# State-space stage of a three-layer block: the D term summed on TensorE, one gate multiply on VectorE, and the delta units on a grid of four states

## The chip, the cores and the metric

The kernel runs on one core of a Trainium2 chip. The metric is the device time of one execution in microseconds; the kernel before took 1893.08 us as the median of three runs (1889.43 to 1894.84). All data are 32-bit floats. The engines are named as the profile names them: PE is TensorE, PEld its weight loads, DVE VectorE, ACT ScalarE, POOL GpSimd, SP the queue that issues most transfers.

## The reference, cut to what matters

Three layers follow each other, each with a layer norm ahead and a residual around it: cross attention, a state-space layer (Mamba), and a mixture of experts. Only the middle one is touched.

```python
xc = silu(conv(x_e) + conv_b)                      # causal, 4 taps per channel
delta_r, Bmat, Cmat = split(xc @ W_x)              # 64, 16 and 16 columns
delta = softplus(delta_r @ W_dt + b_dt)
deltaA = exp(delta[..., None] * A)                 # 16 states per channel
deltaB_x = delta[..., None] * Bmat[:, :, None, :] * xc[..., None]
H[t] = deltaA[t] * H[t-1] + deltaB_x[t]            # the scan over 64 positions
y = einsum('bldn,bln->bld', H, Cmat) + xc * D[None, None, :]
y = y * silu(z)
return y @ W_out
```

There are 1024 tokens (16 sequences of 64), 512 model channels and 1024 inner channels.

## The kernel before

Channels lie on the 128 partitions, tokens along the free axis. The tokens are cut into NQ = 4 quarters of 256 tokens (4 sequences), the inner channels into JD = 8 groups (index `j`), and each group has N = 16 states (index `n`). A quarter therefore has 8 x 16 = 128 state steps, numbered T = 16j + n, and the stage has 512.

One state step (`step` on each engine) is a line of small 128x256 operations: ACT makes `dA` = exp(delta x A) (L1094); DVE makes the input term `bx` = dx x B (L1166, into a PSUM bank, called `bank_dx` in the rows) and scans (L1208, into `state`); POOL multiplies the state by C (L926, into `state_C`); PE adds that into the bank `bankY[j % 2]` by a matmul with the identity (L1007). ACT has three `dA` buffers, so it makes the `dA` of step T as soon as the scan of T-3 is over. `state_C` has four buffers. At n = 15 DVE makes `dx` = delta x xc for the next group (L1157).

While the steps of a quarter run, the next quarter is prepared, on the same engines. `quarters` writes the order by hand: for each T, first `slot(q, T)` of the quarter that is prepared, then `step(q - 1, j, n)`. So quarter 0 is prepared alone, the steps of quarters 0 to 2 have preparation between them, and those of quarter 3 have none. In a quarter's slots every 8 states (`UNIT`) carry one channel group of the input projection (L944 on PE, two times four matmuls), the convolution (ACT's products L1040 and L1045, POOL's additions L911), the tanh of both branches on ACT (L1051, L1057) and two gates on DVE (`gate_x` L1115, `gate_z` L1120, which writes `yz`). From T = 76 come x times W_x, and from T = D0 = 86 the delta units: every third state (`DUNIT` = 3) one group gets its matmul with W_dt on PE (L975), Abs and Relu on ACT (L1065, L1066, three slots later), Exp on ACT (L1070, one slot later), and three operations on DVE in the slots D0+6, D0+7, D0+8 (`log_rest`, L1130, L1133, L1136): u + 1 - 1, u minus that, and the addition of the result into delta. They keep what rounding 1 + u loses. At T = 117 ACT takes one logarithm over all eight groups (L1085, a table load ahead of it and another behind it), and at T = 123 and 124 DVE adds it (L1147).

When a group's 16 states are summed, `gate_y` works on it in the steps n = 5 and 6 of the next group: at n = 5 `gsum` (called y_sum in the rows) = xc x D + bankY (L1174), at n = 6 `yz` = gsum x 0.5 x yz (L1180). The factor 0.5 is there because `gate_z` writes twice the silu. The output projection of a finished quarter (`out_part`, L997, 16 matmuls of 512 columns, at T = 6, 10, ... 34 and 42 ... 70) and its addition (`add_out`, L1187) lie in the steps of the next quarter.

Every engine works through its own queue in order; they wait for each other through semaphores (`sc` for scans, `da_ok` for dA, `hc_ok` for state_C, `y_mm` for sums, `yo` for gated groups, `part_ok` for finished units).

## Time and profile before

| | us |
|---|---|
| median of three runs | 1893.08 |
| the profiled execution's own time | 1893.84 |
| its span | 1892.1 |
| state-space steps, first scan to last | 807.2 to 1383.6 |
| DVE busy in the whole span | 1384.1 |
| POOL busy | 543.9 |

The span runs from the first to the last instruction of one profiled execution. In the page, "idle before" is time in which an engine did nothing ahead of the operation named, and what ended it. Step times are read as the distance from one scan's start to the next: an operation that follows another directly starts about 0.08 us before the first is over, so durations alone add up to more than the time that passes.

### The profile page before, as it was taken

The numbers are of one execution on the slowest core, as the hardware profiler recorded it, in microseconds if no ns is written. First come the engines' busy times: TensorE is split into PE (matmuls) and PEld (weight loads), VectorE is DVE, ScalarE is ACT, GpSimd is POOL, SyncE is SP. The second block draws the span as 40 slices with busy tenths as digits, with TensorE's granted clock in tenths as the row PEclk, the third lists the DMA queues.
The fourth block names the chain that finished last, engine by engine and source line by source line (L and its number), as shares of the span: only waits on it lengthen the run. The fifth ranks groups of instructions, "written<-read, shape, count | busy, mean of one in ns | idle before, by whom it ended". The sixth has DMA issues, their size and how long they took to land. (4 is left out here: it accounts for less than half of the span.)

```text
span 1892.1 us, 26892 instructions
## 1 busy us (share of the span) xinstructions
PE 1680.0 (89%) x7634; PEld 1271.1 (67%) x7634; DVE 1384.1 (73%) x2411; ACT 1081.0 (57%) x1945; POOL 543.9 (29%) x705
## 2 busy tenths in 40 slices
PE   6899999999999986688799899878873999999996
PEld 4488888888888874465366457434352788888884
DVE  4255556555565562399999999999953899999995
ACT  2644444444444433666666566555522788888884
POOL 0200000000000002278688678667723011111011
PEclk9899999999999997799789879879975999999998
DMA  5000001000012004411211201200056076445112
GB/s 206 28 28 29 29 28 56 28 28 28 28 41 76 1 1 105 157 46 45 90 34 56 90 23 45 90 0 1 1 196 223 18 243 217 161 161 166 27 29 61
DMA packets 87568, 138.01 MB, mean 73 GB/s; under 512 B 11040, under 2 KB 43952, under 8 KB 87456
## 3 DMA queue, kind: packets, MB, share of 16 engines
q1 hardware_dynamic: 81840, 123.73, 19.2%
q0 software_dynamic: 5648, 13.37, 3.4%
q8 instruction: 31, 0.51, 0.1%
q14 instruction: 49, 0.40, 0.1%
HBM read 225.22 MB, written 20.92 MB: 130 GB/s over the span
## 5 line engine op out<-in xcount | busy, mean ns | idle before, releaser
L1007 PE MATMUL bankY<-state_C,ident 128*128 128x256 f32 x1024 | 363.9, 456 | 85.4 <-POOL state_C L926 82.4
L926 POOL TENSOR_TENSOR state_C<-state,BC_rows 128x256 f32<-128x256 f32 x512 | 389.8, 761 | 168.6 <-DVE state L1208 158.8
L1208 DVE TENSOR_TENSOR_SCAN state<-dA,bank_dx 128x256 f32<-128x256 f32 x512 | 345.0, 674 | 13.2 <-DVE bank_dx L1166 8.2
L1007 PEld LDWEIGHTS bankY<-state_C,ident 128*128 128x128 f32 x1024 | 188.3, 211 | 240.7 <-POOL state_C L926 194.3
L1094 ACT ACTIVATE dA<-delta,channel_params 128x252 f32<-128x252 f32 x512 | 248.3, 502 | 131.3 <-DVE state L1208 129.2
L661 DVE TENSOR_REDUCE neg_max<-bankS 128x1 f32<-128x512 f32 x128 | 88.3, 690 | 213.6 <-PE bankS L526 208.2
L1166 DVE TENSOR_TENSOR bank_dx<-bank_dx,BC_rows 128x256 f32<-128x256 f32 x512 | 210.7, 412 | 1.1
L262 PE MATMUL bankJ<-Wv_HL,ctxT_HL 128*128 128x512 f32 x768 | 195.1, 404 | 1.5 <-DVE ctxT_HL L275 1.5
L262 PE MATMUL bankJ<-ctxT_HL,Wk_HL 128*128 128x512 f32 x768 | 192.2, 399 | 0.0
L855 POOL DMA_DIRECT2D channel_params<-in_L_attn_A_log x1 | 0.9, 913 | 628.7 <-POOLq L491 628.7
L262 PEld LDWEIGHTS bankJ<-Wv_HL,ctxT_HL 128*128 128x128 f32 x768 | 144.4, 193 | 32.4 <-issue 1.9
L287 ACT ACTIVATE K_stacked<-bankJ,bk 64x512 fp32r<-64x512 f32 x128 | 87.3, 682 | 132.4 <-PE bankJ L262 130.8
L262 PEld LDWEIGHTS bankJ<-ctxT_HL,Wk_HL 128*128 128x128 f32 x768 | 139.6, 188 | 27.4
L610 ACT ACTIVATE prob<-bankS,neg_max 128x512 f32<-128x512 f32 x128 | 87.9, 687 | 94.9 <-DVE neg_max L661 93.7
L1569 PE MATMUL bankB<-weight_pieces_HL,slot_rowsT_HL 128*128 128x512 f32 x552 | 135.5, 402 | 7.0 <-DVE weight_pieces_HL L1684 7.0
L1591 PE MATMUL bankOut<-weight_pieces_HL,hiddenT_HL 128*128 128x512 f32 x552 | 134.7, 400 | 3.7 <-DVE weight_pieces_HL L1684 3.7
L544 PE MATMUL bankO<-V,probT 128*128 128x64 f32 x1024 | 130.0, 270 | 0.0
L1569 PE MATMUL bankA<-weight_pieces_HL,slot_rowsT_HL 128*128 128x512 f32 x552 | 128.9, 389 | 0.0
L544 PEld LDWEIGHTS bankO<-V,probT 128*128 128x128 f32 x1024 | 127.1, 194 | 1.3
L1569 PEld LDWEIGHTS bankB<-weight_pieces_HL,slot_rowsT_HL 128*128 128x128 f32 x552 | 104.9, 193 | 29.1 <-DVE weight_pieces_HL L1684 4.2
L1591 PEld LDWEIGHTS bankOut<-weight_pieces_HL,hiddenT_HL 128*128 128x128 f32 x552 | 101.5, 190 | 28.1 <-DVE weight_pieces_HL L1684 4.0
L1684 DVE TENSOR_TENSOR weight_pieces_HL<-Woe,weight_pieces_HL 128x1024 fp32r<-128x1024 f32 x92 | 108.2, 1218 | 16.4 <-ACT weight_pieces_HL L1622 16.4
(223 smaller groups left out, 2724.2 us busy)
## 6 DMA issues: line engine op xcount, KB each, us to landing
Ve<-in_L_ffn_V SPq DMA_DIRECT2D x25, 2048.0 KB
We<-in_L_ffn_W SPq DMA_DIRECT2D x25, 2048.0 KB
Woe<-in_L_ffn_W_out SPq DMA_DIRECT2D x25, 2048.0 KB
ctx_rows<-in_ctx SPq DMA_DIRECT2D x16, 1024.0 KB, 5.5
Win<-in_L_attn_W_in SPq DMA_DIRECT2D x64, 256.0 KB, 2.9
BC_rows<-bc_scratch SPq DMA_DIRECT2D x16, 1024.0 KB, 10.6
slot_rows_scratch<-zeros SPq DMA_DIRECT2D x23, 258.0 KB, 6.5
slot_rows<-slot_rows_scratch SPq DMA_DIRECT2D x23, 256.0 KB, 2.7
```

The lines of the kernel that those rows point to most:

```text
L262: mm = pe.matmul(bankJ[u % 2][:, :], lhs, rhs, start=(k == l == r == 0), stop=(k == KD - 1 and l == 1))
L544: mm = pe.matmul(bankO[:, u, :], probT[:, u % 2, k, :], V[:, b, k, 64 * u:64 * u + 64], start=(k == 0), stop=(k == KC - 1))
L610: act.activation(prob[:, u % 2, :], bankS[u % 2][:, :], ACT.Exp, bias=nmax[:, b, u:u + 1], accum_out=rsum[:, b, u:u + 1]).then_inc(s_exp, 1)
L661: dve.tensor_reduce(nmax[:, b, u:u + 1], bankS[u % 2][:, :], AX.X, ALU.max, negate=True).then_inc(s_max, 1)
L926: pl.tensor_tensor(hc[:, n % 4, :], hs[:, n % 4, :], BC[:, q % 2, 1, n, :], ALU.mult).then_inc(hc_ok, 1)
L1007: pe.matmul(bankY[j % 2][:, 0:QT], ident[:, :], hc[:, n % 4, :], start=(n == 0), stop=(n == N - 1)).then_inc(y_mm, 1)
L1094: act.activation(batches(dA[:, i % NA, :])[:, :, 1:S], batches(delta[:, q % 2, j, :])[:, :, 1:S], ACT.Exp, scale=chan[:, j, n:n + 1]).then ...
L1166: last["bx"][n] = c.count(dve.tensor_tensor(bx[i % NX], dx, BC[:, q % 2, 0, n, :], ALU.mult))
L1208: dve.tensor_tensor_scan(hs[:, n % 4, :], dA[:, i % NA, :], bx[i % NX], 0.0, ALU.mult, ALU.add).then_inc(sc, 1)
L1569: mm = pe.matmul(bank[h][:, :], xT[:, b, l, k, :], ring[:, k, r, 512 * h:512 * h + 512], start=(k == l == r == 0), stop=(k == KD - 1 and l ...
L1591: mm = pe.matmul(bankO[:, :], yT[:, l, j, :], ring[:, c, r, 512 * h:512 * h + 512], start=(j == l == r == 0), stop=(j == JF - 1 and l == 1))
L1684: dve.tensor_tensor(ring[:, k, 1, :], whole_piece(m, buf[m == O_], k), ring[:, k, 0, :], ALU.subtract).then_inc(lo, 1)
```

## The change

- `gate_y` becomes one multiply at n = 5, `yz` = bankY x yz. `gsum` is gone.
- The term xc x D is made by ACT (`scale_xc`, into a new tile `xc_D`), for each group in step n = 6 of the group before, and for the very first at the first step; PE adds it to `bankY` by one more identity matmul ahead of the group's first state.
- The factor 0.5 goes into `Wout`, which DVE halves once, in two operations of 128x2048, at T = 86 of the preparation of quarter 0; the output projection waits for that (`wo_ok`) instead of the load.
- In the delta units ACT makes 1 + u (`one_plus`, one slot behind Exp), DVE does (1 + u) - 1 - u in one operation at D0+6 and subtracts it from delta at D0+7. Units come every fourth state (`DUNIT` = 4), the logarithm at T = 122, and its additions at T = 125 and 126.

```diff
-            XDBL, XCP, D0, DUNIT, LOG, SUM = 76, 84, 86, 3, 117, 123
+            XDBL, XCP, D0, DUNIT, LOG, SUM = 76, 84, 86, 4, 122, 125
...
-                            pe.wait_ge(wo_in, 16)
+                            pe.wait_ge(wo_ok, 1)
...
                         if n == 0:
                             pe.wait_ge(yo, J + 1)
+                            pe.wait_ge(xD_ok, J + 1)
+                            pe.matmul(bankY[j % 2][:, 0:QT], ident[:, :], xD[:, :], start=True, stop=False)
...
+                    def scale_xc(q, j):
+
+                        if JD * q + j:
+                            act.wait_ge(y_mm, 4 + N * (JD * q + j - 1) + 1)
+                        act.wait_ge(xs, 2 + (JD * (q + 1) if j == 0 else JD * q + j + 1))
+                        act.activation(xD[:, :], xc[:, q % 2, j, :], ACT.Copy,
+                                       scale=chan[:, j, CD:CD + 1]).then_inc(xD_ok, 1)
+
+                    def one_plus(q, u, k):
+                        act.wait_ge(u_ok, JD * q + u + 1)
+                        act.wait_ge(part_ok, JD * q + u + 1)
+                        act.activation(spc[:, :], uq(q)[:, u, :], ACT.Identity, bias=1.0).then_inc(up_ok, 1)
...
+                        if i == 0:
+                            scale_xc(0, 0)
+                        if n == 6 and JD * q + j + 1 < JD * NQ:
+                            scale_xc(*divmod(JD * q + j + 1, JD))
...
                         if part == 0:
-                            dve.wait_ge(u_ok, U + 1)
-                            dve.wait_ge(part_ok, U + 1)
-                            last["rest"] = c.count(dve.tensor_scalar(spc[:, :], uu, 1.0, -1.0, ALU.add, ALU.add))
-                        elif part == 1:
-                            dve.wait_ge(chain, last["rest"])
-                            last["rest"] = c.count(dve.tensor_tensor(spc[:, :], uu, spc[:, :], ALU.subtract))
+                            dve.wait_ge(up_ok, U + 1)
+                            last["rest"] = c.count(dve.scalar_tensor_tensor(spc[:, :], spc[:, :], -1.0, uu,
+                                                                            ALU.add, ALU.subtract))
                         else:
                             dve.wait_ge(chain, last["rest"])
-                            dve.tensor_tensor(dl, dl, spc[:, :], ALU.add).then_inc(part_ok, 1)
+                            dve.tensor_tensor(dl, dl, spc[:, :], ALU.subtract).then_inc(part_ok, 1)
...
+                        if q == 0 and T == D0:
+                            dve.wait_ge(wo_in, 16)
+                            for h in range(2):
+                                w = Wout[:, JD // 2 * h:JD // 2 * (h + 1), :]
+                                c.count(dve.tensor_scalar(w, w, 0.5, None, ALU.mult))
+                            dve.wait_ge(chain, c.base + c.k)
+                            dve.sem_inc(wo_ok, 1)
...
-                    def gate_y(q, j, part):
-
-                        if part == 0:
-                            dve.wait_ge(y_mm, 4 + N * (JD * q + j + 1))
-                            dve.wait_ge(yo, 2 + JD * q + j)
-                            last["gate"] = c.count(dve.scalar_tensor_tensor(
-                                gsum[:, :], xc[:, q % 2, j, :], chan[:, j, CD:CD + 1], bankY[j % 2][:, 0:QT],
-                                ALU.mult, ALU.add))
-                        else:
-                            dve.wait_ge(chain, last["gate"])
-                            g = yz[:, q % NY, j, :]
-                            dve.scalar_tensor_tensor(g, gsum[:, :], 0.5, g, ALU.mult, ALU.mult).then_inc(yo, 1)
+                    def gate_y(q, j):
+
+                        dve.wait_ge(y_mm, 4 + N * (JD * q + j + 1))
+                        g = yz[:, q % NY, j, :]
+                        dve.tensor_tensor(g, bankY[j % 2][:, 0:QT], g, ALU.mult).then_inc(yo, 1)
...
-                        if i >= N and n in (5, 6):
-                            gate_y(*before, n - 5)
+                        if i >= N and n == 5:
+                            gate_y(*before)
```

How this moves instructions is seen in the order of the queues. The first place is VectorE in quarter 0, at n = 5 and 6 of a group with projection around it. Before, with the two halves of the gate (L1174, L1180), `gate_z` (L1120), scans (L1208) and input terms (L1166):

```order
L1208 SCALAR_TENSOR_TENSOR state<-dA,bank_dx 128x256
L1174 SCALAR_TENSOR_TENSOR y_sum<-xc,channel_params,bankY 128x256
L1166 TENSOR_TENSOR bank_dx<-bank_dx,BC_rows 128x256
L1208 SCALAR_TENSOR_TENSOR state<-dA,bank_dx 128x256
L1120 SCALAR_TENSOR_TENSOR yz<-tanh,bank_z 128x256
L1180 SCALAR_TENSOR_TENSOR yz<-y_sum,yz 128x256
L1166 TENSOR_TENSOR bank_dx<-bank_dx,BC_rows 128x256
L1208 SCALAR_TENSOR_TENSOR state<-dA,bank_dx 128x256
L1166 TENSOR_TENSOR bank_dx<-bank_dx,BC_rows 128x256
```

and in the changed kernel, where L1197 is the gate, L1140 is `gate_z`, L1225 the scan and L1190 the input term:

```order
L1225 SCALAR_TENSOR_TENSOR state<-dA,bank_dx 128x256
L1197 TENSOR_TENSOR yz<-bankY,yz 128x256
L1190 TENSOR_TENSOR bank_dx<-bank_dx,BC_rows 128x256
L1225 SCALAR_TENSOR_TENSOR state<-dA,bank_dx 128x256
L1140 SCALAR_TENSOR_TENSOR yz<-tanh,bank_z 128x256
L1190 TENSOR_TENSOR bank_dx<-bank_dx,BC_rows 128x256
L1225 SCALAR_TENSOR_TENSOR state<-dA,bank_dx 128x256
```

One operation stands at n = 5 and none at n = 6 but `gate_z`.

The second place is ScalarE around the logarithm, with preparation of quarter 1 in the steps of quarter 0. Before (L1094 is dA, L1065, L1066 and L1070 are a delta unit's Abs, Relu and Exp, L1085 the logarithm):

```order
L1065 ACTIVATE yz<-bank_dt,channel_params 128x256
L1066 ACTIVATE delta<-bank_dt,channel_params 128x256
L1094 ACTIVATE dA<-delta,channel_params 128x4x63
L1070 ACTIVATE yz<-yz 128x256
L1094 ACTIVATE dA<-delta,channel_params 128x4x63 x6
L1085 ACT_TABLE_LOAD
L1085 ACTIVATE yz<-yz 128x2048
L1094 ACT_TABLE_LOAD
L1094 ACTIVATE dA<-delta,channel_params 128x4x63 x19
```

and in the changed kernel (L1114 is dA, L1069, L1073 and L1086 a delta unit's Relu, Exp and 1 + u, L1080 is `scale_xc`, L1101 the logarithm):

```order
L1069 ACTIVATE delta<-bank_dt,channel_params 128x256
L1114 ACTIVATE dA<-delta,channel_params 128x4x63
L1073 ACTIVATE yz<-yz 128x256
L1080 ACTIVATE xc_D<-xc,channel_params 128x256
L1114 ACTIVATE dA<-delta,channel_params 128x4x63
L1086 ACTIVATE log_rest<-yz 128x256
L1114 ACTIVATE dA<-delta,channel_params 128x4x63 x3
L1101 ACT_TABLE_LOAD
L1101 ACTIVATE yz<-yz 128x2048
L1114 ACT_TABLE_LOAD
L1114 ACTIVATE dA<-delta,channel_params 128x4x63 x12
L1080 ACTIVATE xc_D<-xc,channel_params 128x256
```

Six dA stood between the last Exp and the logarithm; now three stand between the last 1 + u and it, and 12 instead of 19 from it to the next quarter's first extra operation, which is `scale_xc` now.

The third place is TensorE at the start of a group in the projection part of quarter 0, in the changed kernel (L1010 is the sum over states, L945 the projection, L1008 the new matmul):

```order
L945 MATMUL bank_z<-xnT,Win 128x256
L1010 MATMUL bankY<-state_C,ident 128x256
L945 MATMUL bank_x<-xnT,Win 128x256
L1008 MATMUL bankY<-xc_D,ident 128x256
L1010 MATMUL bankY<-state_C,ident 128x256
L945 MATMUL bank_x<-xnT,Win 128x256
L1010 MATMUL bankY<-state_C,ident 128x256
```

One matmul is new, once in 16 states; the rows around it stand as they did before.

## Rows read from the trace of the kernel before

**Rows 1.** The page's costliest groups: busy, mean ns, idle before and its releaser.
```profile
L1208 DVE TENSOR_TENSOR_SCAN state<-dA,bank_dx 128x256 f32<-128x256 f32 x512 | 345.0, 674 | 13.2 <-DVE bank_dx L1166 8.2
...
L1166 DVE TENSOR_TENSOR bank_dx<-bank_dx,BC_rows 128x256 f32<-128x256 f32 x512 | 210.7, 412 | 1.1
```

**Rows 2.** Stretches (quarter 1, steps 16-31, 88-127): length, PE, PEld, DVE, ACT, POOL busy, clock.
```profile
973.35:991.69 18.34, 17.66 (x74) 13.49 (x73) 17.89 (x41) 12.61 (x31) 16.10 (x23) 1.00 0.20 59
...
1054.84:1107.45 52.61, 43.81 (x96) 20.99 (x96) 49.94 (x114) 31.43 (x69) 32.83 (x41) 0.66 0.18 67
```

**Rows 3.** Timeline of DVE, gate without projection: start us, us, operation.
```profile
1277.62 0.67 DVE L1208 TENSOR_TENSOR_SCAN state<-dA,bank_dx 128x256 f32<-128x256 f32 x1
...
1278.92 0.67 DVE L1208 TENSOR_TENSOR_SCAN state<-dA,bank_dx 128x256 f32<-128x256 f32 x1
...
1280.16 0.68 DVE L1208 TENSOR_TENSOR_SCAN state<-dA,bank_dx 128x256 f32<-128x256 f32 x1
...
1281.07 0.67 DVE L1208 TENSOR_TENSOR_SCAN state<-dA,bank_dx 128x256 f32<-128x256 f32 x1
```

**Rows 4.** Timeline of DVE, gate with projection around it, steps 36 to 38.
```profile
1014.60 0.67 DVE L1208 TENSOR_TENSOR_SCAN state<-dA,bank_dx 128x256 f32<-128x256 f32 x1
...
1016.00 0.69 DVE L1208 TENSOR_TENSOR_SCAN state<-dA,bank_dx 128x256 f32<-128x256 f32 x1
1016.61 0.40 DVE L1120 SCALAR_TENSOR_TENSOR yz<-tanh,bank_z 128x256 f32<-128x256 f32 x1
1016.92 0.85 DVE L1180 SCALAR_TENSOR_TENSOR yz<-y_sum,yz 128x256 f32<-128x256 f32 x1
...
1018.03 0.67 DVE L1208 TENSOR_TENSOR_SCAN state<-dA,bank_dx 128x256 f32<-128x256 f32 x1
```

**Rows 5.** Timeline of DVE, steps 44 and 45, where no gate stands.
```profile
1023.82 0.67 DVE L1208 TENSOR_TENSOR_SCAN state<-dA,bank_dx 128x256 f32<-128x256 f32 x1
...
1025.21 0.69 DVE L1208 TENSOR_TENSOR_SCAN state<-dA,bank_dx 128x256 f32<-128x256 f32 x1 [0.41 <-DVE bank_dx L1166]
```

**Rows 6.** The gate's two operations by line: min/median/max ns.
```profile
L1174 DVE SCALAR_TENSOR_TENSOR y_sum<-xc,channel_params,bankY x32: 451/453/479, 828.1 to 1386.5; 128x256 f32<-128x256 f32 x32
...
L1180 DVE SCALAR_TENSOR_TENSOR yz<-y_sum,yz x32: 397/413/947, 829.8 to 1387.0; 128x256 f32<-128x256 f32 x32
```

**Rows 7.** Timeline of PE: pairs of passes in projection, at full clock.
```profile
1016.54 0.59 PE L944 MATMUL bank_z<-xnT,Win 128*128 128x256 f32 x2
1016.97 0.59 PE L1007 MATMUL bankY<-state_C,ident 128*128 128x256 f32 x2
```

**Rows 8.** Timeline of DVE and PE, a delta unit at half clock, and step 111.
```profile
1065.62 0.67 DVE L1208 TENSOR_TENSOR_SCAN state<-dA,bank_dx 128x256 f32<-128x256 f32 x1
...
1068.30 1.22 PE L975 MATMUL bank_dt<-x_dbl,Wdt 64*128 64x256 f32 x2
...
1070.88 0.69 DVE L1208 TENSOR_TENSOR_SCAN state<-dA,bank_dx 128x256 f32<-128x256 f32 x1
...
1084.35 0.95 DVE L1157 TENSOR_TENSOR bank_dx<-delta,xc 128x256 f32<-128x256 f32 x1
```

**Rows 9.** Timeline of ACT and DVE around the logarithm.
```profile
1089.27 1.28 ACT L1085 ACT_TABLE_LOAD   x1
1090.56 1.91 ACT L1085 ACTIVATE yz<-yz 128x2048 f32<-128x2048 f32 x1
...
1091.43 0.67 DVE L1208 TENSOR_TENSOR_SCAN state<-dA,bank_dx 128x256 f32<-128x256 f32 x1
...
1094.38 0.69 DVE L1208 TENSOR_TENSOR_SCAN state<-dA,bank_dx 128x256 f32<-128x256 f32 x1 [1.56 <-issue]
```

**Rows 10.** Timeline, preparation of quarter 0: DVE's wait, ACT's end.
```profile
786.45 0.29 DVE L1130 TENSOR_SCALAR log_rest<-yz 128x256 f32<-128x256 f32 x1 [7.96 <-ACT yz L1070]
...
800.03 0.41 ACT L1070 ACTIVATE yz<-yz 128x256 f32<-128x256 f32 x1
800.46 1.28 ACT L1085 ACT_TABLE_LOAD   x1
```

More of the change, by code:

```diff
@@ L772, in build @@
             th = sb("tanh", [P, 2, QT])
-            gsum = sb("y_sum", [P, QT])
+            xD = sb("xc_D", [P, QT])
             spc = sb("log_rest", [P, QT])
@@ L803, in build @@
             d_mm = sem("dt_done")
+            xD_ok, wo_ok = sem("xc_D_ready"), sem("wout_halved")
             abs_ok = sem("abs_ready")
             d_rd = sem("dt_read")
-            u_ok = sem("exp_done")
+            u_ok, up_ok = sem("exp_done"), sem("one_plus_done")
             part_ok, ln_ok = sem("delta_part_ready"), sem("log_done")
@@ L1005, in step @@
                             pe.wait_ge(yo, J + 1)
+                            pe.wait_ge(xD_ok, J + 1)
+                            pe.matmul(bankY[j % 2][:, 0:QT], ident[:, :], xD[:, :], start=True, stop=False)
                         pe.wait_ge(hc_ok, 4 + J * N + n + 1)
                         pe.matmul(bankY[j % 2][:, 0:QT], ident[:, :], hc[:, n % 4, :],
-                                  start=(n == 0), stop=(n == N - 1)).then_inc(y_mm, 1)
+                                  start=False, stop=(n == N - 1)).then_inc(y_mm, 1)
                         if q > 0 and N * j + n in OUT:
@@ L1074, in slot @@
                                 (pad_x, UNIT, (PAD,)), (conv, UNIT, TAP), (tanh_z, UNIT, (TANH_Z,)), (tanh_x, UNIT, (TANH_X,)),
-                                (rectify, DUNIT, (D0 + 3,)), (exp_abs, DUNIT, (D0 + 4,))):
+                                (rectify, DUNIT, (D0 + 3,)), (exp_abs, DUNIT, (D0 + 4,)), (one_plus, DUNIT, (D0 + 5,))):
                             for k, first in enumerate(places):
@@ L1127, in log_rest @@
                         if part == 0:
-                            dve.wait_ge(u_ok, U + 1)
-                            dve.wait_ge(part_ok, U + 1)
-                            last["rest"] = c.count(dve.tensor_scalar(spc[:, :], uu, 1.0, -1.0, ALU.add, ALU.add))
-                        elif part == 1:
-                            dve.wait_ge(chain, last["rest"])
-                            last["rest"] = c.count(dve.tensor_tensor(spc[:, :], uu, spc[:, :], ALU.subtract))
+                            dve.wait_ge(up_ok, U + 1)
+                            last["rest"] = c.count(dve.scalar_tensor_tensor(spc[:, :], spc[:, :], -1.0, uu,
+                                                                            ALU.add, ALU.subtract))
                         else:
                             dve.wait_ge(chain, last["rest"])
-                            dve.tensor_tensor(dl, dl, spc[:, :], ALU.add).then_inc(part_ok, 1)
+                            dve.tensor_tensor(dl, dl, spc[:, :], ALU.subtract).then_inc(part_ok, 1)
                     def slot(q, T):
-                        for what, first, every, parts in ((gate_z, GATE_Z, UNIT, 1), (gate_x, GATE_X, UNIT, 1), (log_rest, D0 + 6, DUNIT, 3)):
+                        if q == 0 and T == D0:
[5 more added lines that the diff above has]
+                            dve.sem_inc(wo_ok, 1)
+                        for what, first, every, parts in ((gate_z, GATE_Z, UNIT, 1), (gate_x, GATE_X, UNIT, 1), (log_rest, D0 + 6, DUNIT, 2)):
                             for part in range(parts):
@@ L1219, in _ @@
                         count_x(t)
-                    for part in range(2):
-                        gate_y(NQ - 1, JD - 1, part)
+                    gate_y(NQ - 1, JD - 1)
                     for t in range(3, 5):
```

## The prediction, made before the changed kernel ran

> **What bounds the kernel now.** Read first the costliest groups. In the state-space steps VectorE has two operations per state, the scan (674 ns) and its input term (412 ns), 512 of each, and waits only 13.2 + 1.1 us ahead of them all [rows 1]. The busy time by stretch says the same: VectorE is busy 17.89 of 18.34 us in 16 states with projection [rows 2]. So the stage costs what VectorE's queue costs, plus a few waits, and a microsecond taken from that queue is a microsecond of the kernel unless the next engine is close. In the projection stretch it is close: TensorE shows 17.66 busy of 18.34, GpSimd 16.10. In steps 88 to 127 the waits are larger (49.94 of 52.61, granted clock 0.66 of the full 2.4 GHz, so mostly its lower level, 1.2 GHz).
>
> The timeline then gives the unit of count. Two scans with nothing but an input term between them start 0.91 us apart (1280.16 to 1281.07) [rows 3]. Everything beyond 0.91 between two scans is the price of what stands there.
>
> **The gate where nothing is prepared.** The step with L1174 lasts 1.30 us (1277.62 to 1278.92), that with L1180 1.24 (to 1280.16) [rows 3]: 0.39 and 0.33 over the base, 0.72 the pair. One multiply takes their place. No row shows its exact form. L1174 reads the same bank through VectorE for 0.39 net, and L1120 and L1180 without a wait last 0.40, so 0.32 net [rows 4, 6]; I take 0.33 and keep 0.39 as the other end. The pair saves 0.39 (0.33 at the least). Such gates are the 8 in quarter 3's steps, one at step 5 of quarters 1 and 2, and one at step 85 in quarters 0, 1, 2: 13, 5.1 us. The last group's gate, behind the last scan, also loses an operation on the way to the output matmuls, 0.4 us.
>
> **The gate with projection around it.** Here the two halves are unlike. The step with L1174 lasts 1.40 (1014.60 to 1016.00) [rows 4]. But so does the step 1023.82 to 1025.21, which holds no gate at all: the scan waits 0.41 for something (the page names VectorE's own term, long done; ScalarE, which makes the last convolution product and a tanh before this dA, is what is left) [rows 5]. So L1174 lies inside a wait that comes anyway, its removal brings nothing, and the new multiply is hidden there as well. The step with L1180 lasts 2.03, of which L1120 is 0.33 and the base 0.91: L1180 costs 0.79, because it runs 0.85 instead of 0.40 [rows 4]. Its spread is 397 to 947 ns while L1174's is 451 to 479 over the same 32 gates [rows 6]. L1180 reads two tiles of SBUF, L1174's second tensor is in PSUM, and GpSimd works without a pause at this place. The new multiply has PSUM and SBUF inputs, like L1174, and stands in the other step. So 0.79 goes whole. There are four such gates in each of quarters 0 to 2 (steps 21, 37, 53, 69): 12 x 0.79 = 9.5 us. If the new multiply were held up as L1180 is, 12 x 0.45 = 5.4 of it would come back.
>
> The Trainium skill (SBUF — State Buffer, Who interferes with whom) states that a VectorE instruction with two SBUF inputs contends with a GpSimd instruction that reads SBUF, and one with at most one does not. By it the new multiply can't be held, and the new merged operation of the delta units can: it would cost up to 0.45 more in each of 24 units, 11 us, were GpSimd running when it is issued. The merged operation is the first behind a scan, before GpSimd takes that scan's result up; L1180 at the same place runs 0.40 [rows 3, 6].
>
> **The delta units, steps 88 to 127.** Removed from VectorE: L1130, 0.29 long, 0.20 net [rows 10], for 8 units 1.6 us a quarter. The gate at step 101 was 0.39 + 0.86 (L1180 runs its longest, 0.94, behind another operation [rows 6]) and becomes 0.33: 0.9. At step 117 the first half lay in the logarithm's wait and the second cost 0.33; the new one costs 0.33. At step 111 `dx` (L1157) stands behind a delta operation and is held up as L1180 is, 0.95 against some 0.40 to 0.43 [rows 6, 8]; on the new grid nothing stands ahead of it: 0.5. Together 3.0 us a quarter.
>
> Against that stand two waits. First the logarithm. Now scan 117 begins 2.95 after scan 116, 2.04 over the base, and it is reached 3.82 after the logarithm's start at 1090.56: 1.91 for it, 1.28 for a table load, the rest for a dA and the handing over [rows 9]. In the changed order the last subtraction stands at step 121 and the logarithm at 122. Counted from the end of that subtraction it is 0.05 and the same 3.82, 3.87 us until scan 122. VectorE in this time has scan 121 and two input terms, 1.15. The wait is 2.7, so 0.7 more than the 2.04 now. The first table load runs ahead of the wait in both. Nothing else queues badly there: the additions at 125 and 126 are as long as before and the next quarter's dA waits for them no earlier than at scan 125.
>
> Second the unit's own round. A unit goes scan 97, GpSimd, the matmuls of TensorE at 1.2 GHz (the W_dt one lasts 1.22), Abs and Relu, dA, scan 101: 1065.62 to 1070.88 is 5.26 us for four states [rows 8]. VectorE's own work in them was 5.1, so little was waited. It becomes 4.3 to 4.6 (4 x 0.91, 0.67 for the two operations, 0.33 where a gate is). The round doesn't get shorter, so every unit in which the clock is low lasts 5.0 to 5.26. Three or four units a quarter are (97 to 113): 0.3 to 0.9 each, 2.2 to 3.1 with a smaller wait at 89, against 1.8 of such waits now. That gives back 0.4 to 1.3.
>
> A quarter so saves 3.0 - 0.7 - 0.4 to 1.3 = 1.0 to 1.9, I take 1.5: three quarters 4.5 us. ScalarE itself has room (31.43 busy of 52.61 [rows 2]); its new 1 + u (by L1070's 0.41 [rows 10]) fits in the pause in which it waits for the W_dt matmul. In the preparation of quarter 0 that is so too, but behind the last Exp, where a table load starts at once (800.46) [rows 10], it delays the stage by 0.4.
>
> **What lies beside other work.** The halving of Wout is 16 times the elements of L1130's 0.29 in two operations, at most 4.6 us, in a pause of 7.96 [rows 10]; without that cover it would be 4.6 once. `scale_xc` (at most 0.45 by the same row, 32 times) runs on ScalarE, which is busy 12.61 of 18.34 [rows 2]; uncovered, 14 us in all.
>
> **TensorE's new matmul.** A 256-column matmul of two passes costs 0.43 (1016.54 to 1016.97) and a 512-column one twice that [rows 7]. Steps 16 to 31 hold 16 of the sum, 16 of projection, 4 of output: 17.2 us; with the new one 17.6. The new period is 18.34 - 0.79 = 17.55. So TensorE becomes the equal of VectorE in the two blocks of quarters 1 and 2 that have four output matmuls; four buffers of state_C smooth it. I charge 0.1 for each of four blocks, 0.4 in all. The bound from above: its pauses stay as they are (1.1 a block) and it paces the block at 18.7, which takes the whole 0.79 and 0.4 more from four blocks, 4.8.
>
> **The sum.** 5.1 + 0.4 + 9.5 + 4.5 - 0.4 (start) - 0.4 (TensorE) = 18.7 us. Against the profiled execution's own 1893.84 that is 1875.1; it stands 0.8 above the median, so 1874.4 to 1875.1. I say 1875.
>
> **The rivals.**
> A: smaller gain, since TensorE stands at 1.2 GHz in more of the delta part. For it speaks that the mean clock there is 0.66 [rows 2]; against it that this is the present value and most of the units are in the sum already. Four more units a quarter at 5.26 instead of 4.3: 4 x 0.96 x 3 = 11.5, gain 7. With half of that, or TensorE's 4.8, or the multiply held up (5.4), it is 13. So 1881 to 1887, and I let the case begin at 1880.
> B: larger gain, since the clock stays at 2.4 GHz in these units. TensorE has the same work in less time. Then the round is 1.0 shorter and the units last 4.3: 2.3 us x 3 more, gain 25.5, 1868. The Trainium skill (TensorE: Matmul & The Clock Gate, What's actually happening) states that the clock is granted by how busy the array has lately been. By that rule a denser queue should help, and the trace has 1.00 where TensorE is busy 17.66 of 18.34 us and 0.66 where it is busy 43.81 of 52.61 [rows 2]; but the waits that the new grid brings thin it out again.
> C: no change that can be measured. ScalarE would have to be late for scan after scan by its 32 + 24 new operations (0.45 each, 25 us), half of which would leave 1888. Its 5.7 us of pause in each block speak against.
> D: slower. One mechanism: the denser projection blocks bring TensorE to its limit, it waits for GpSimd now and then, and the clock falls to 1.2 GHz inside a block. A block of 17.6 us of matmuls then takes 35.3, 17.7 more. From one such block on the gain is gone, with two the kernel takes 1893 + 17 = 1910. Against it: 1.00 in the block shown.
>
> **Chances and range.** Forecast (1870 to 1880) 0.57, A 0.2, B 0.1, C 0.08, D 0.05. This kernel's measurement tells 0.3%, 5.7 us, from no change. Faster: 0.57 + 0.2 + 0.1 and nothing of C = 0.87; same 0.08; slower 0.05. The range takes in B's better half and most of A: 1867 to 1886.
>
> **What would show it.** In the changed profile: scans 36 and 38 of quarter 1 3.4 - 0.8 = 2.65 us apart; the step with the gate in quarter 3 at 1.24 and the next at 0.91; the multiply at 0.40 to 0.45 in all 32; the scan behind the logarithm 3.6 behind the one before; units of 5.0 to 5.3 where the clock is low; steps 16 to 31 of quarter 1 in 17.55 to 17.7. The forecast is wrong if TensorE, not VectorE, is without pause in the projection stretch and its period is over 18, or if the clock of steps 88 to 127 is far from 0.66.

## The result, and the profile after

The changed kernel takes 1870.49 us as the median of four runs (1868.15 to 1874.29), against 1892.86 before: a ratio of 0.9884 (95% interval 0.9872 to 0.9896), 22.4 us faster. The forecast was 1875, a gain of 18 to 19, and a range of 1867 to 1886. The sign, the range and most of the terms held. One term was mis-sized: the delta part (steps 88 to 127 of quarters 0 to 2) gave twice what was said.

The busy time by stretch of the changed kernel shows it. The stretches are steps 16 to 31 of quarter 1, its steps 88 to 127, and of these 97 to 108; they answer to [rows 2]. Columns: length, busy PE, PEld, DVE, ACT, POOL with their counts, granted clock, share of the DMA engines, GB/s.

```profile
966.67:984.25 17.58, 17.58 (x75) 13.99 (x74) 17.05 (x39) 12.25 (x32) 15.92 (x23) 1.00 0.21 62
1044.71:1094.05 49.34, 34.87 (x101) 16.03 (x100) 46.14 (x104) 34.05 (x79) 32.67 (x41) 0.92 0.18 73
1055.29:1068.54 13.25, 10.22 (x32) 4.45 (x30) 13.25 (x32) 9.08 (x25) 9.30 (x13) 1.00 0.00 1
```

A block with projection lasts 17.58 instead of 18.34 us (17.55 was forecast), the delta part 49.34 instead of 52.61 (51.1 was forecast), and its clock is 0.92 instead of 0.66. From the starts of all 512 scans the stage's gain can be summed without a rest:

| part of the stage | before | after | gain | forecast |
|---|---|---|---|---|
| steps 16-79 of quarters 0, 1, 2 | 219.29 | 210.10 | 9.2 | 9.5 (9.1 with the 0.4 charged for TensorE) |
| quarter 3, and steps 0-15, 80-87 of the others | 199.65 | 194.55 | 5.1 | 5.1 |
| steps 88-127 of quarters 0, 1, 2 | 157.41 | 148.04 | 9.4 | 4.5 |
| first scan to last | 576.3 | 552.7 | 23.7 | 19.1 |

The first scan starts 0.3 us later (0.4 was charged), but this is no test of that term: with the same operations ahead of it, it starts at 806.1 in one run below (grid3) and at 807.5 here. From the last scan's start to the end of the last group's gate it is 3.30 us instead of 3.80, where 0.4 was forecast; the whole stretch behind the last scan differs by 0.1 only. The span is 1868.6 instead of 1892.1. The difference of the medians, 22.4, lies below the 23.5 of the two profiled executions; the executions of either kernel spread over about 6 us.

The timeline of DVE at the gate with projection around it, in the changed kernel (start us, us, operation), answers to [rows 4]:

```profile
1006.40 0.68 DVE L1225 TENSOR_TENSOR_SCAN state<-dA,bank_dx 128x256 f32<-128x256 f32 x1
1006.99 0.40 DVE L1197 TENSOR_TENSOR yz<-bankY,yz 128x256 f32<-128x256 f32 x1
...
1007.80 0.69 DVE L1225 TENSOR_TENSOR_SCAN state<-dA,bank_dx 128x256 f32<-128x256 f32 x1
1008.41 0.40 DVE L1140 SCALAR_TENSOR_TENSOR yz<-tanh,bank_z 128x256 f32<-128x256 f32 x1
...
1009.05 0.68 DVE L1225 TENSOR_TENSOR_SCAN state<-dA,bank_dx 128x256 f32<-128x256 f32 x1
```

The step with the multiply still lasts 1.40, as the one with L1174 did, and the next one 1.25 instead of 2.03. (These are steps 52 to 54. The texts before the result call the rows at 1014.60 steps 36 to 38, and those at 1023.82 steps 44 and 45; counted from the block's start at 1010.62 they are 52 to 54 and 60 and 61. The pattern is that of every block.) By line, min/median/max ns, the multiply, the halving of Wout and `scale_xc`:

```profile
L1197 DVE TENSOR_TENSOR yz<-bankY,yz x32: 397/399/425, 828.4 to 1363.1; 128x256 f32<-128x256 f32 x32
L1160 DVE TENSOR_SCALAR Wout<-Wout x2: 1220/1220/1220, 775.8 to 777.0; 128x2048 f32<-128x2048 f32 x2
L1080 ACT ACTIVATE xc_D<-xc,channel_params x32: 490/497/509, 805.1 to 1334.2; 128x256 f32<-128x256 f32 x32
```

The logarithm, ACT and DVE of the changed kernel, answers to [rows 9]:

```profile
1082.04 1.91 ACT L1101 ACTIVATE yz<-yz 128x2048 f32<-128x2048 f32 x1 [0.67 <-DVE delta L1153]
...
1082.25 0.68 DVE L1225 TENSOR_TENSOR_SCAN state<-dA,bank_dx 128x256 f32<-128x256 f32 x1
...
1085.85 0.69 DVE L1225 TENSOR_TENSOR_SCAN state<-dA,bank_dx 128x256 f32<-128x256 f32 x1 [2.60 <-issue]
```

Scan 122 begins 3.60 after scan 121, which is the 3.6 of the forecast: 2.69 over the base, 0.65 more than the logarithm cost before.

The prediction had named a sign by which it would be wrong: the clock of steps 88 to 127 far from 0.66. That sign came, with 0.92. Of its other sign one half came, as TensorE is without pause in steps 16 to 31 (17.58 of 17.58) and VectorE is not (17.05), and the other half, a period over 18, did not.

### The profile page after: what moved, and what is told of

The parts are those of the page before. It is cut to its first block and busy times, and to the rows that moved or that the text cites. A ratio compares the mean times of both kernels' runs of the same rounds, so it can differ in the third digit from the quotient of the medians.

```text
span 1868.6 us, 27022 instructions
## 1 busy us (share of the span) xinstructions
PE 1661.0 (89%) x7698; PEld 1271.1 (68%) x7698; DVE 1358.1 (73%) x2349; ACT 1097.4 (59%) x2009; POOL 543.4 (29%) x705
## 5 line engine op out<-in xcount | busy, mean ns | idle before, releaser
L1010 PE MATMUL bankY<-state_C,ident 128*128 128x256 f32 x1024 | 338.9, 422 | 77.9 <-POOL state_C L927 75.8
L1225 DVE TENSOR_TENSOR_SCAN state<-dA,bank_dx 128x256 f32<-128x256 f32 x512 | 346.5, 677 | 15.8 <-issue 7.8
L1010 PEld LDWEIGHTS bankY<-state_C,ident 128*128 128x128 f32 x1024 | 177.1, 196 | 213.9 <-POOL state_C L927 192.1
L1114 ACT ACTIVATE dA<-delta,channel_params 128x252 f32<-128x252 f32 x512 | 248.0, 500 | 96.5 <-DVE state L1225 94.7
L1190 DVE TENSOR_TENSOR bank_dx<-bank_dx,BC_rows 128x256 f32<-128x256 f32 x512 | 211.3, 413 | 1.1
```

What stands on the lines that cost most here:

```text
L1010: pe.matmul(bankY[j % 2][:, 0:QT], ident[:, :], hc[:, n % 4, :], start=False, stop=(n == N - 1)).then_inc(y_mm, 1)
L1114: act.activation(batches(dA[:, i % NA, :])[:, :, 1:S], batches(delta[:, q % 2, j, :])[:, :, 1:S], ACT.Exp, scale=chan[:, j, n:n + 1]).then ...
L1190: last["bx"][n] = c.count(dve.tensor_tensor(bx[i % NX], dx, BC[:, q % 2, 0, n, :], ALU.mult))
L1225: dve.tensor_tensor_scan(hs[:, n % 4, :], dA[:, i % NA, :], bx[i % NX], 0.0, ALU.mult, ALU.add).then_inc(sc, 1)
```

## The experiments

Theory after the result: the gate's terms are as forecast, and the delta part gained more because TensorE's clock mostly stayed at its upper level (2.4 GHz) there; at the lower level TensorE's matmuls make a unit's round longer than VectorE's own work for four states. Rivals: the gates are worth less and the new grid more than said; or the clock is a by-product and worth nothing.

**The gate half alone.** The delta units stand as before.

```diff
-            XDBL, XCP, D0, DUNIT, LOG, SUM = 76, 84, 86, 4, 122, 125
+            XDBL, XCP, D0, DUNIT, LOG, SUM = 76, 84, 86, 3, 117, 123
...
-                                (rectify, DUNIT, (D0 + 3,)), (exp_abs, DUNIT, (D0 + 4,)), (one_plus, DUNIT, (D0 + 5,))):
+                                (rectify, DUNIT, (D0 + 3,)), (exp_abs, DUNIT, (D0 + 4,))):
...
+                            last["rest"] = c.count(dve.tensor_scalar(spc[:, :], uu, 1.0, -1.0, ALU.add, ALU.add))
```

> The gate half of the change alone: one multiply, xc x D by ScalarE and TensorE, Wout halved; the delta units as before (every third state, three VectorE operations, logarithm at 117). Theory of the prediction (terms add up): 9.5 us from the 12 gates with projection around them, 5.1 from the 13 without, 0.4 at the end, and 0.9 from each gate at step 101, 2.7 in all: 17 to 18 us faster than before, steps 16 to 31 of quarter 1 at 17.6. Rival (the gain of the changed kernel comes mostly from the delta grid and the higher TensorE clock): under 13 us. On the clock: if the denser queue of the gates holds it at 2.4 GHz, steps 88 to 127 show over 0.9 here too and still last about 51, since VectorE's own work of 5.1 us for four states covers the unit's round.

Ratio 0.9928 (0.9911 to 0.9944), median 1877.63 against 1893.43. By the runs it gains 13.6 us (ratio) or 15.8 (medians), less than the 17 to 18 expected. The scans span 557.4 us, 19.0 less than before. Steps 16 to 79 and quarter 3 are, to 0.05 us in each quarter, those of the changed kernel, so these two terms of the sum are shown. Why the runs gain less than the scans of the profiled execution is open. Its first scan is 1.7 us later, and 1.5 of that lies between the last `gate_x` of the preparation and the first W_dt matmul (8.03 us instead of 6.48); a run below that changes nothing there (gsum_psum) shows 8.06 as well. Its delta part takes 51.63 us in quarter 1, and the clock is not held:

```profile
1047.89:1099.52 51.63, 40.52 (x101) 20.18 (x100) 48.05 (x112) 32.39 (x71) 33.10 (x41) 0.75 0.19 70
```

**The delta half alone.** The kernel before with units every fourth state, 1 + u on ScalarE and the later logarithm.

```diff
-            XDBL, XCP, D0, DUNIT, LOG, SUM = 76, 84, 86, 3, 117, 123
+            XDBL, XCP, D0, DUNIT, LOG, SUM = 76, 84, 86, 4, 122, 125
...
-                                (rectify, DUNIT, (D0 + 3,)), (exp_abs, DUNIT, (D0 + 4,))):
+                                (rectify, DUNIT, (D0 + 3,)), (exp_abs, DUNIT, (D0 + 4,)), (one_plus, DUNIT, (D0 + 5,))):
```

> The delta half alone: every fourth state, 1 + u by ScalarE, two VectorE operations, logarithm at 122; the gate as before in two operations. If the terms add up, this is what gate_only leaves of the 22.4 us: 4 to 6.5 us faster, where the clock stays high (units of 4.3 us for four states, steps 88 to 127 at 49.5 to 50); 1 to 2 us faster if the clock falls at step 97 as before, with units of 5.0 to 5.3 and the block at 51 to 51.5. Rival (the later logarithm and the additional ScalarE work eat it): no gain or slower by up to 2 us.

Ratio 0.9987 (0.9978 to 0.9997), median 1890.74: 2.5 to 2.7 us, between the two cases. The delta part of quarter 1 lasts 51.06, and its steps 97 to 108 have a clock of 0.65:

```profile
1064.85:1079.53 14.68, 13.47 (x30) 7.05 (x30) 13.85 (x33) 8.60 (x24) 9.38 (x13) 0.65 0.03 13
```

The clock is at its lower level from step 99 to 106. The two rounds that this touches (scans 97 to 101 and 101 to 105) take 4.99 and 5.37 us, the next one 4.32; in quarter 2 the clock stayed up and steps 97 to 108 last 13.64.

The halves' ratios multiply to 0.9915, 16 us, and the whole change has 22. This does not show that the halves help each other: by the scans of the profiled executions they give 19.0 and 5.8 us alone, 24.8 together, and the whole change 23.7 (in the delta part 4.8 and 6.0 against 9.4). The 5 to 6 us that the runs' ratios leave over are not found in the state-space steps. The profiled execution of the delta half is 3.9 us longer outside them, 1.4 ahead of the first scan and 2.5 behind the last; the cause is open.

**The port.** The kernel before, with the gate's sum written back into its PSUM bank.

```diff
                             last["gate"] = c.count(dve.scalar_tensor_tensor(
-                                gsum[:, :], xc[:, q % 2, j, :], chan[:, j, CD:CD + 1], bankY[j % 2][:, 0:QT],
+                                bankY[j % 2][:, 0:QT], xc[:, q % 2, j, :], chan[:, j, CD:CD + 1], bankY[j % 2][:, 0:QT],
                                 ALU.mult, ALU.add))
...
-                            dve.scalar_tensor_tensor(g, gsum[:, :], 0.5, g, ALU.mult, ALU.mult).then_inc(yo, 1)
+                            dve.scalar_tensor_tensor(g, bankY[j % 2][:, 0:QT], 0.5, g, ALU.mult, ALU.mult).then_inc(yo, 1)
```

> The kernel before with one change: the gate's sum (xc x D + bankY) is written back into bankY instead of an SBUF tile, so its second operation reads PSUM and SBUF instead of two SBUF tiles. Theory (VectorE is held by GpSimd's instruction when it reads two SBUF tiles): the second operation lasts about 0.40 in all 32 places, the 12 in projection and the 3 at step 102 lose 0.45 to 0.5 each, 6 to 7 us faster. Rival (it lasts long because another operation stands directly ahead of it, or waits on its own semaphore): 0.85 as before, no gain; in-place use of the bank could even cost 0.05 x 32 = 1.6 us.

Ratio 0.9973 (0.9964 to 0.9983), 5.1 us (6 to 7 were expected; by the scans it is 7.8). The second operation by line, min/median/max ns:

```profile
L1180 DVE SCALAR_TENSOR_TENSOR yz<-bankY,yz x32: 396/408/424, 830.9 to 1379.9; 128x256 f32<-128x256 f32 x32
```

Its longest is 424 ns where it was 947 [rows 6], at the same place in the queue and behind the same `gate_z`. In projection the step lasts 1.58 instead of 2.03. So what made it long is that both its tensors were in SBUF, not its neighbour or its semaphore. That is more than half of the 0.79 that was counted per gate.

**More TensorE work, and it is faster.** The kernel before with unused matmuls in the delta part.

```diff
                         pe.wait_ge(hc_ok, 4 + J * N + n + 1)
+                        if q < NQ - 1 and 88 <= N * j + n < 124 and n % 2:
+                            pe.matmul(bank_x[:, 0:QT], ident[:, :], hc[:, n % 4, :], start=True, stop=True)
```

> The kernel before with additional TensorE work: in steps 88 to 123 of quarters 0 to 2 every second state has one more identity matmul into a bank that is free then, its result is not used. Question: does the clock follow how busy TensorE is, and what is a high clock worth to the kernel before? Theory: the clock of steps 88 to 127 rises from 0.66 to over 0.85, and the time hardly moves (0 to 1.5 us faster), since with units every third state VectorE's work covers the round. Rival (the high clock alone is worth what the prediction missed): 4 to 6 us faster. If the clock does not rise, the added matmuls at 0.86 each make the block slower, by up to 10 us in all.

Ratio 0.9987 (0.9978 to 0.9997), 2.5 us faster. The delta part of quarter 1 (to be read against [rows 2]) and its steps 97 to 108:

```profile
1053.06:1103.56 50.50, 40.39 (x132) 22.32 (x132) 48.58 (x114) 31.68 (x69) 33.56 (x41) 0.97 0.18 69
1063.85:1078.97 15.12, 13.19 (x46) 7.03 (x44) 15.12 (x39) 9.23 (x24) 9.83 (x13) 1.00 0.00 0
```

50.50 instead of 52.61, with 36 more passes recorded. Expected were 0 to 1.5 us. The interval of the runs, 0.6 to 4.2, leaves that open, but the scans span 5.3 us less, and the delta parts 2.0, 2.1 and 1.3 us less in quarters 0, 1 and 2. In quarter 1, 1.0 us of this is waits ahead of scans 101, 107 and 110, which the prediction had put to the clock. The rest it had counted as VectorE's own: scan 102 comes 1.58 behind 101 instead of 2.12, and scan 111 1.71 behind 110 instead of 2.25 (`dx` is 0.42 long where it was 0.95).

The clock alone does not decide step 102. In quarter 2, where it is up too, L1180 (L1182 in this kernel) again takes 0.94 us. In both quarters GpSimd's multiply starts 0.15 to 0.16 us ahead of it; in quarter 1 VectorE's operation then takes 0.42 and GpSimd's 1.16, in quarter 2 they take 0.94 and 0.82. What decides between the two is not shown.

**Less TensorE work, and it is slower.** The changed kernel with narrow matmuls for half the states of the delta part, which leaves a part of their terms out of y.

```diff
-                        pe.matmul(bankY[j % 2][:, 0:QT], ident[:, :], hc[:, n % 4, :],
+                        w = 16 if q < NQ - 1 and N * j + n >= 88 and n % 4 in (3, 0) else QT
+                        pe.matmul(bankY[j % 2][:, 0:w], ident[:, :], hc[:, n % 4, 0:w],
```

> The changed kernel with less TensorE work in the delta part: in steps 88 to 127 of quarters 0 to 2 the sums of the states n % 4 = 3 and 0 take 16 instead of 256 columns, so a part of their terms is missing from y. The sums and matmuls that stand in a delta unit's round (n % 4 = 1, 2 and W_dt) stay whole. Theory (the clock follows how busy TensorE is, and the fourth-state grid is fast only at 2.4 GHz): the clock falls in these steps, units last 5.0 us for four states instead of 4.3, steps 97 to 109 go from 13.25 to 15.0, and the kernel is 5 to 8 us slower than the changed one, though it does less work: 13 to 18 us under before. Rival (less matmul work is no loss, the round is not set by the clock): as the changed kernel or faster, 13.25.

1885.12 us, ratio to before 0.9959 (0.9945 to 0.9974): 14.6 us slower than the changed kernel, more than the 5 to 8 expected. The clock is at its lower level (1.2 GHz) from about step 93 to the end of each of the three quarters:

```profile
1048.98:1102.69 53.71, 40.15 (x101) 24.68 (x100) 46.95 (x105) 33.89 (x79) 32.61 (x41) 0.55 0.18 67
1060.04:1075.85 15.81, 13.41 (x34) 8.47 (x33) 13.65 (x32) 9.47 (x26) 9.27 (x12) 0.50 0.00 1
```

Its timeline of DVE has scans 97 and 101 of quarter 1 at

```profile
1060.03 0.69 DVE L1226 TENSOR_TENSOR_SCAN state<-dA,bank_dx 128x256 f32<-128x256 f32 x1 [0.40 <-DVE bank_dx L1191]
...
1065.30 0.69 DVE L1226 TENSOR_TENSOR_SCAN state<-dA,bank_dx 128x256 f32<-128x256 f32 x1 [0.53 <-DVE bank_dx L1191]
```

5.27 us for a unit of four states; [rows 8] gave 5.26 for the same round. Steps 97 to 108 take 15.81 = 3 x 5.27 against 13.25 = 3 x 4.42 of the changed kernel, in which VectorE is busy 13.25 of 13.25. So the round that the forecast assumed is right for the lower level. The delta part then lasts 53.7, not the 51.1 of the forecast, with the clock low for longer than in the kernel before (0.55 against 0.66); by the scans of the three quarters it is 13.7 us more than in the changed kernel.

**The grid by itself.** The changed kernel with its units back on every third state and the logarithm at 117.

```diff
-            XDBL, XCP, D0, DUNIT, LOG, SUM = 76, 84, 86, 4, 122, 125
+            XDBL, XCP, D0, DUNIT, LOG, SUM = 76, 84, 86, 3, 117, 123
```

> The changed kernel with only the places set back: units every third state, logarithm at 117, its additions at 123 and 124; ScalarE's 1 + u and the two VectorE operations stay. Question: what is the grid of four worth by itself? With the clock high, 97 to 109 about 13.9 against 13.25, 109 to 128 24.8 against 25.5: 0 to 2 us slower than the changed kernel, 20 to 22 under before. If the clock falls as in the kernel before, the units of three states suffer less than those of four, and it equals the changed kernel. Rival (the grid of four and the later logarithm are what made the change faster): 4 to 6 us slower than the changed kernel.

1872.06 us, ratio 0.9893 (0.9874 to 0.9911), 1.6 above the changed kernel and inside the spread. The delta part takes 49.3, 50.9 and 49.4 us. The clock fell for 3.4 us within steps 96 to 111 in quarters 0 and 2, and for 10.2 us in quarter 1. The grid of four is worth at most 1 to 2 us, and that comes from quarter 1: there steps 97 to 120 take 26.96 on the grid of four and 30.65 here, but 29.1 and 29.2 here in the other quarters, and the later logarithm gives back 2.7 (11.80 against 9.10 for the rest).

**The gate half at the upper clock.** The gate half with the added matmuls.

```diff
                         pe.wait_ge(hc_ok, 4 + J * N + n + 1)
+                        if q < NQ - 1 and 88 <= N * j + n < 124 and n % 2:
+                            pe.matmul(bank_x[:, 0:QT], ident[:, :], hc[:, n % 4, :], start=True, stop=True)
```

> The gate half alone with the same additional matmuls. The two halves alone gave 15.8 and 2.7 us, together 22.4. Theory (what the halves lack when alone is the clock of the delta part): with the clock held, steps 97 to 109 at 14.0 to 14.2 and 109 to 121 at 15.2, 2 to 3 us faster than gate_only, 18 to 19 under before. Rival (the halves depend on each other in another way): as gate_only.

Ratio 0.9900 (0.9882 to 0.9917), median 1873.11, 4.5 us under the gate half alone; by the scans 2.6, of which 2.4 in the delta parts. Steps 97 to 108 take 14.73 in all quarters (14.0 to 14.2 were expected), where without the matmuls they took 14.72, 16.04 and 14.73, and the clock of the delta part of quarter 1 is 0.97. So the clock was worth 2.4 us to the gate half, 1.3 in quarter 1 and 1.1 in quarter 0. It is not shown to be what the halves lack, since by the scans they lack nothing.

**The same matmuls, by the same two lines, in the changed kernel.**

> The changed kernel with the additional matmuls of before_filler (every second state of steps 88 to 123, results unused). If the changed kernel already has what the clock can give, the time stays within 1.5 us of it and the 97 to 109 stretch at 13.25; if its executions differ from the one profiled and the clock falls in some of them, the median gains 1 to 3 us.

1878.00 us, ratio 0.9932 (0.9914 to 0.9950), 7.5 slower than the changed kernel. I had expected no more than 1.5. The clock is 1.00 throughout steps 97 to 108, and they take 13.97 instead of 13.25:

```profile
1058.44:1072.41 13.97, 12.06 (x46) 7.23 (x44) 13.57 (x32) 9.35 (x26) 9.62 (x13) 1.00 0.01 2
```

One added matmul stands in front of the sum of step 97, another before that of 101, so in the unit's round. A unit lasts 4.66 us where VectorE's own work set 4.42 on average, and VectorE is busy 13.57 of 13.97: at the upper level, too, the round is within 0.43, what one such matmul costs [rows 7], of being the limit. By the scans that is 4.2 us; where the rest is I did not find (the span is 5.2 longer).

**The next wait.** The changed kernel with the convolution's last product one state later, its last addition at 15 and the tanh at 18.

```diff
-            UNIT, XMM, ZMM, PAD, TAP, ADD = 8, (0, 1, 2, 3), (4, 5, 6, 7), 8, (9, 10, 11, 13), (11, 12, 14)
-            TANH_Z, GATE_Z, TANH_X, GATE_X = 13, 14, 17, 19
+            UNIT, XMM, ZMM, PAD, TAP, ADD = 8, (0, 1, 2, 3), (4, 5, 6, 7), 8, (9, 10, 11, 14), (11, 12, 15)
+            TANH_Z, GATE_Z, TANH_X, GATE_X = 13, 14, 18, 19
```

> The changed kernel with the convolution's last product one state later (13 to 14), its last addition at 15 instead of 14 and the tanh of x at 18 instead of 17, so that the dA of step 13 of each unit no longer stands behind a product that waits for GpSimd. Theory (the 0.49 us wait of steps 5 and 13 in every 8 is ScalarE's, set by GpSimd's first addition): steps 13 go from 1.40 to 0.91, steps 5 to 1.24, since the multiply is then no longer hidden; 0.65 us for each 16 states in projection and 0.74 in the first, 7 to 8 us faster than the changed kernel. Rival (TensorE, which has 17.6 us of matmuls in a block with four output matmuls, is the bound now): the period of such a block stays at 17.4 to 17.6 in quarters 1 and 2 and only quarter 0 gains, 3 us in all.

1862.28 us, ratio 0.9837 (0.9817 to 0.9857), 8.2 faster than the changed kernel, by the scans 7.7; 7 to 8 were expected. The wait of [rows 5] is gone in quarter 0 wherever it stood: its steps 16 to 79 take 66.33 instead of 69.23. Two scans of quarter 1, steps 44 and 45, the same place in the pattern:

```profile
991.61 0.67 DVE L1225 TENSOR_TENSOR_SCAN state<-dA,bank_dx 128x256 f32<-128x256 f32 x1
...
992.51 0.68 DVE L1225 TENSOR_TENSOR_SCAN state<-dA,bank_dx 128x256 f32<-128x256 f32 x1
```

But in the first blocks of quarter 1 TensorE is without any pause and VectorE is not, here in steps 16 to 31 (columns as above):

```profile
960.94:978.03 17.09, 17.09 (x73) 13.54 (x72) 16.88 (x40) 11.95 (x31) 15.72 (x23) 1.00 0.22 63
```

So the wait of 0.49 was ScalarE's, behind the product that waits for GpSimd. With it gone, steps 16 to 79 still take 68.70 and 69.29 in quarters 1 and 2 against 66.33; 1.2 of this stood there before too, at scans 39 and 76. The rest is TensorE, as the rival had it for these quarters: over steps 16 to 79 of quarter 1 it is busy 67.56 of 68.70 us, ScalarE waits up to 2.2 us for its `bank_x`, and the dA stands behind that in ScalarE's queue.

**A faster kernel.** The retimed one, against which the edit is shown, with units every third state, a fourth dA buffer (the 1 + u tile moves into a free half of a PSUM bank to make room) and the logarithm's additions at 121.

```diff
-            spc = sb("log_rest", [P, QT])
-            NA = 3
+            NA = 4
...
+            spc = bank_z[1][:, QT:2 * QT]
...
-            XDBL, XCP, D0, DUNIT, LOG, SUM = 76, 84, 86, 4, 122, 125
+            XDBL, XCP, D0, DUNIT, LOG, SUM = 76, 84, 86, 3, 117, 121
```

> The retimed convolution, units every third state with the logarithm at 117 and its additions at 121 and 122, and a fourth dA buffer; room for it comes from moving the 1 + u tile into a free half of a PSUM bank. Theory: scan 117 then has one more dA ahead of the two table loads, so the logarithm's wait falls from 2.7 to 1.5 us; with the units, steps 88 to 127 at 48.3 to 49.5 instead of 49.4; with the retimed part 8 to 10 us faster than the changed kernel, 30 to 32 under before. Rival: as for the retimed kernel, TensorE holds the projection blocks, 4 to 5 us faster than the changed kernel.

1857.70 us, ratio 0.9818 (0.9797 to 0.9838), 35 under before and 12.8 under the changed kernel (8 to 10 were expected). Scan 117 comes 2.05 behind scan 116:

```profile
1068.72 0.67 DVE L1225 TENSOR_TENSOR_SCAN state<-dA,bank_dx 128x256 f32<-128x256 f32 x1
...
1070.77 0.69 DVE L1225 TENSOR_TENSOR_SCAN state<-dA,bank_dx 128x256 f32<-128x256 f32 x1 [0.71 <-DVE bank_dx L1190]
```

of which the multiply is 0.33: the logarithm costs 0.8, where it cost 2.0 before, 2.7 in the changed kernel and 2.0 in grid3, which has the same grid and three dA buffers. With one dA more ahead of the two table loads it fell further than the 1.5 expected. The projection part of quarter 1, steps 16 to 79:

```profile
959.65:1027.56 67.91, 66.77 (x276) 51.09 (x275) 67.50 (x154) 47.53 (x117) 60.89 (x86) 1.00 0.19 55
```

It takes 0.8 us less than with three dA buffers. TensorE and VectorE are now both busy but for 1.1 and 0.4 us of it, so little is left in this part for either alone. A single block says less: steps 16 to 31 take 16.68, less than the 17.6 of TensorE's matmuls that belong to them, because TensorE falls further behind the scans within them (its sum starts 3.1 us after the scan at step 17 and 4.2 at step 32).

**Its units one state later.**

```diff
-            XDBL, XCP, D0, DUNIT, LOG, SUM = 76, 84, 86, 3, 117, 121
+            XDBL, XCP, D0, DUNIT, LOG, SUM = 76, 84, 87, 3, 118, 122
```

> The fastest kernel so far with its delta units one state later (87, logarithm 118, additions 122 and 123), so that dx of step 95 no longer stands behind a delta operation and is not held up by GpSimd. Theory: step 95 goes from 2.14 to about 1.38, of which a delta operation's 0.33 only moves: 0.4 to 0.5 us a quarter; step 111 keeps its collision; 1 to 2 us faster than it. Rival (the logarithm one step later falls worse): no gain.

1856.62 us, ratio 0.9814 (0.9796 to 0.9831), not to be told from the last one. Step 95 went from 2.14 to 1.38 as expected, but scan 118 comes 2.23 behind 117 with no multiply in it, 1.3 instead of 0.8, which takes that back. Both theories were partly right, and the sum is nothing.

## Why the prediction came out as it did

- *VectorE's queue sets the time.* Right: outside the delta part every term that was read as distance over the 0.91 us base came back to within 0.4 us. Quarter 3 fell from 125.3 to 122.2.
- *L1174 is hidden with projection around it, L1180 costs 0.79.* Right in both parts: 9.2 us instead of 9.5. The cause named for the 0.45 in it, two SBUF inputs against a busy GpSimd, is shown by gsum_psum.
- *The new multiply at 0.33 net, never held up.* Right: 397 to 425 ns in 32 places. The Trainium skill (SBUF — State Buffer, Who interferes with whom) states that a VectorE instruction with at most one SBUF input does not contend with GpSimd, and the trace agrees. The merged delta operation, with two, was 398 to 426; that this is so because it stands first behind a scan is argued and was not tested.
- *The logarithm waits 2.7.* Right: 2.69.
- *The unit's round.* Here the prediction failed. It read 5.26 us from a unit at 1.2 GHz, took that level for 3 or 4 units a quarter as before, and so gave back 0.4 to 1.3 us a quarter. The round at 1.2 GHz is as it said (5.27 in after_thin), but in the changed kernel steps 97 to 108 ran at 2.4 GHz in quarters 1 and 2 and all but 3.4 us in quarter 0, and a unit took 4.42. The term of the delta part was 4.5 us and measured 9.4: with the logarithm's 0.65 taken out, a quarter gained 3.8 us where 1.7 to 2.6 were counted. Nor do its parts stand as they were divided: before_filler has 5.4 of the 9.4 without any of the change, among it `dx` at step 111 and, in two quarters, L1180 at step 102, which the working had as VectorE's own. The case stood there as rival B, with a chance of 0.1 and 1868; the time came out between it and the forecast, and the range holds it because it was drawn to take in half of B.
- *TensorE is charged 0.1 in four blocks.* Nothing of it is seen: 17.58 in all. It is the equal of VectorE, as said, and holds it up as soon as VectorE is quicker (retime). Its 17.6 us of matmuls bind over several blocks and not within one, since a block took 16.68 in the faster kernel while TensorE fell behind.
- *`scale_xc` at most 0.45.* It is 0.50, and no price of it is seen. *Halving at most 4.6:* 2.4, in the pause.

Of the clock, the runs show this: in the delta part of the kernel before it rose from 0.66 to 0.97 by added matmuls, and in that of the changed kernel it fell from 0.92 to 0.55 by thinned ones. The Trainium skill (TensorE: Matmul & The Clock Gate, What's actually happening) says that how busy the array has lately been decides, and the runs with more or less work agree in sign. That the change itself held the clock by making the queue denser is the reading that fits (the two halves alone let it fall, in some quarters); no run isolates which part of it did.

## What to carry to other kernels

Read the price of an operation as the distance between two marks of the bounding engine, not as its duration: here one half of a pair was free and the other cost twice its length. Before a stretch is priced at the TensorE clock that the trace shows, ask whether the change alters how densely TensorE works there, and carry both levels as cases with chances to match. Where VectorE and GpSimd work side by side, keep one of VectorE's inputs in PSUM; gsum_psum shows what that is worth.

## What the hardware showed that was not expected

Taking matmul work out of a stretch cost 14.6 us (after_thin), and adding useless matmuls to the kernel before gained 2.5 (before_filler), while the same matmuls cost 7.5 in the changed kernel, whose clock was high without them. Two instructions that meet in the same way need not fare in the same way: with starts alike to 0.02 us, L1180 at step 102 took 0.42 us in one quarter of before_filler and 0.94 in another, and GpSimd's multiply 1.16 and 0.82.
